# Half of layer 1's shared-expert units moved into the drain of its attention, with a new order inside the attention rounds and one block for layer 0's dispatch and experts

## The diff under test

1. Layer 0 and layer 1 rounds: the output transpose of sequence `i-2` and the two copies of it come first in their steps; layer 0's last quarter of attention times values moves from step 1 to step 0; one Newton step of the root-mean-square moves behind the row maxima of step 7, and the second half of a scaling from step 0 to step 1.
2. Layer 0: `dispatch` writes into the block of `expert_blocks`, with no barrier between them.
3. Layer 1: `shared_units` is a function that both `attention` and `finish` call. Units 0 to 3 are placed in the drain rounds, units 4 to 7 stay in `finish`. A unit's down projection goes to the two PSUM banks of its up projections, so two units are in flight in banks 0 to 3, which the scores used.
4. Layer 1: experts 26 to 31 are loaded by SP's queue in `attention`, the other 26 in two transfers after all tokens are placed. TensorE waits for the weights after its first two block transposes.

```diff
+NU = 2 * NBLK
+LATE_EXPERTS = 26
...
+    unit_pe, unit_act, unit_dve = {}, {}, {}
+    if front is not None:
+        unit_pe = {(B + 1, 0): [("up", 0)], (B + 1, 2): [("up", 1)], (B + 1, 3): [("down", 0)], (B + 1, 5): [("down", 1)],
+                   (B + 1, 7): [("up", 2)], (B + 2, 1): [("up", 3)], (B + 2, 2): [("down", 2)], (B + 2, 6): [("down", 3)]}
+        unit_act = {(B + 1, 1): 0, (B + 1, 3): 1, (B + 2, 0): 2, (B + 2, 2): 3}
+        unit_dve = {(B + 1, 1): [("keep", 0)], (B + 1, 3): [("keep", 1)], (B + 1, 4): [("add", 0)], (B + 1, 6): [("add", 1)],
+                    (B + 2, 0): [("keep", 2)], (B + 2, 2): [("keep", 3)], (B + 2, 3): [("add", 2)], (B + 2, 7): [("add", 3)]}
+        front["units_begun"] = 4
...
+                    if j == 0 and multi and live(i - 2):
+                        attend(i - 2, QUADS - 1)
                     if live(i - 1):
                         shifted_scores(i - 1, j)
                     if j == 0 and live(i + 1):
                         proj_v(i + 1)
-                    if j == 1 and live(i - 2):
+                    if j == 1 and not multi and live(i - 2):
                         attend(i - 2, QUADS - 1)
...
+                    if j == 3 and live(i - 2):
+                        out_transpose(i - 2)
                     if j == 4 and live(i + 2):
                         proj_qk(i + 2, 1)
...
                         for n in group_slots[j]:
                             proj_group(i + 1, n)
-                    if j == 3 and live(i - 2):
-                        out_transpose(i - 2)
...
+                    for name, u in unit_pe.get((i, j), []):
+                        if u == 0 and name == "up":
+                            pe.wait_ge(shared_loaded, 16)
+                            pe.wait_ge(exp_done, PAIRS * B)
+                            pe.wait_ge(max_done, PAIRS * B)
+                        front["units"][name](pe, u)
...
+                    if j == 4 and live(i - 2):
+                        out_hi(i - 2)
                     done = i if j == 0 else i + 1
...
-                    if j == 4 and live(i - 2):
-                        out_hi(i - 2)
...
+                    if j == 4 and live(i - 2):
+                        out_lo(i - 2)
                     if live(i):
                         maxima(i, j)
...
                         scale_qk(i + 1, 0)
-                        scale_qk(i + 1, 1)
                     if j == 7 and live(i):
                         stack_maxima(i)
+                    if j == 7 and live(i + 2):
+                        rms_first(i + 2)
+                    if j == 1 and live(i + 1):
+                        scale_qk(i + 1, 1)
...
-                    if j == 4 and live(i - 2):
-                        out_lo(i - 2)
...
                 sp.dma_start(front["ws"][:], front["w_shared"].rearrange("h p n -> p h n")).then_inc(shared_loaded, 16)
+                sp.dma_start(env["wres"][:, LATE_EXPERTS:], front["w_experts"][LATE_EXPERTS:].rearrange("e p n -> p e n")
+                             ).then_inc(front["wres_loaded"], 16)
...
+def shared_units(nc, env, make_sem, psum, ctx, ws, xT):
+    x = env["x"]
+    U1, U2, D = 0, P, 4 * P
...
+    def up(pe, u):
+        blk, half = divmod(u, 2)
+        p, tokens = u % 2, slice(blk * BLK, (blk + 1) * BLK)
+        wait(pe, added, u - 1)
+        for at, bank, done in ((U1, 2 * p, a_ps), (U2, 2 * p + 1, b_ps)):
+            for c in range(FC):
+                last = nc.tensor.matmul(psum[:, bank], ws[:, half, 2 * c * P + at:2 * c * P + at + P],
+                                        xT[:, c, tokens], start=c == 0, stop=c == FC - 1)
+            last.then_inc(done, 1)
+
+    def silu(act, u):
+        act.wait_ge(a_ps, u + 1)
+        wait(act, hid_done, u - 1)
+        nc.scalar.activation(act_out[u % 2][:], psum[:, 2 * (u % 2)], ACT.Silu).then_inc(act_done, 1)
+
+    def keep(dve, u):
+        dve.wait_ge(act_done, u + 1)
+        dve.wait_ge(b_ps, u + 1)
+        wait(dve, down_ps, u - 1)
+        nc.vector.tensor_tensor(hid[u % 2][:], psum[:, 2 * (u % 2) + 1], act_out[u % 2][:], ALU.mult).then_inc(hid_done, 1)
+
+    def down(pe, u):
+        p = u % 2
+        pe.wait_ge(hid_done, u + 1)
+        for q in range(TPB):
+            last = nc.tensor.matmul(psum[:, 2 * p + q // 2, (q % 2) * H:(q % 2 + 1) * H], hid[p][:, q * P:(q + 1) * P],
+                                    ws[:, u % 2, D:D + H], start=q % 2 == 0, stop=True, skip_group_check=True)
+        last.then_inc(down_ps, 1)
+
+    def add(dve, u):
+        dve.wait_ge(down_ps, u + 1)
+        wait(dve, added, u)
+        nc.vector.tensor_tensor(tiles(u), psum[:, 2 * (u % 2):2 * (u % 2) + 2], tiles(u), ALU.add).then_inc(added, 1)
...
             sp.wait_ge(placed, B)
+            for q in range(2):
+                part = slice(q * LATE_EXPERTS // 2, (q + 1) * LATE_EXPERTS // 2)
                 sp.dma_start(wres[:, part], w_all[part].rearrange("e p n -> p e n")).then_inc(wres_loaded, 16)
...
-            if front is not None:
-                pe.wait_ge(front["tab_done"], 1)
-                pe.wait_ge(front["wres_loaded"], 64)
+            pe.wait_ge(begun["tab_done"], 1)
             turn(0)
             turn(1)
+            pe.wait_ge(begun["wres_loaded"], begun["wres_count"])
+            if front is not None:
+                pe.wait_ge(front["units"]["added"], NU)
...
-            dispatch(nc, env, 0, moe[0], dram[0], shared)
-            with stage(nc, "s1_") as alone:
-                expert_blocks(nc, env, 0, dram[0], alone)
+            with ExitStack() as keep, stage(nc, "s1_") as joined:
+                begun = dispatch(nc, env, 0, moe[0], dram[0], joined, keep, shared)
+                expert_blocks(nc, env, 0, dram[0], joined, begun)
```

More of the change, by code:

```diff
@@ L959, in _ @@
                         ln_apply(i + 3)
+                    if (i, j) in unit_act:
+                        front["units"]["silu"](act, unit_act[i, j])
         @block.vector
@@ L1004, in rms_rstd, with rms_first @@
                                                    ALU.mult, ALU.add))
+            def rms_first(s):
+                if not multi:
+                    return
+                v_, g, step = (a[:].rearrange("p t h -> p (t h)") for a in (ss_eps, rs, rs_step))
                 rms_steps(g, step, v_, 1)
@@ L1271, in _ @@
                         moe_apply(m)
+                    for name, u in unit_dve.get((i, j), []):
+                        front["units"][name](dve, u)
             dve.wait_ge(out_added, B)
@@ L1485, in dispatch, with sb, sem @@
     U1, U2, D = 0, P, 4 * P
-    with semaphores(nc) as make_sem, ExitStack() as ctx:
+    make_sem, psum, block = shared_stage
+    def sb(name, shape, dt=F32):
+        return ctx.enter_context(nc.sbuf_tensor(pre + name, shape, dt))
+    def sem(name):
+        return make_sem(pre + name)
+    ws = sb("ws", [P, 2, WCOLS])
+    scores = sb("scores", [P, NT, E])
+    chosen_r = sb("chosen_r", [P, NT, E], F32R)
+    order = [sb(f"order{i}", [P, NT, PAD + E]) for i in range(2)]
+    place = sb("place", [P, NT, E])
@@ new lines, in dispatch @@
+    place_top = sb("place_top", [P, NT, 8])
+    place_at = sb("place_at", [P, NT, 8], I32)
+    count_i = sb("count_i", [E, 1], I32)
+    blocks_i = sb("blocks_i", [E, 1], I32)
+    blocks = sb("blocks", [E, 1])
+    first_block = sb("first_block", [E, 1])
+    end_block = sb("end_block", [E, 1])
+    last_row = sb("last_row", [E, 1])
+    owned = sb("owned", [E, NB])
+    start = sb("start", [E, NB])
+    lists = sb("lists", [E, 2 * NB])
+    ones = sb("ones", [E, P])
+    act_out = [sb(f"act_out{i}", [P, BLK]) for i in range(2)]
@@ new lines, in dispatch @@
+    hid = [sb(f"hid{i}", [P, BLK]) for i in range(2)]
+    ps_a, ps_b = [psum[:, i] for i in range(2)], [psum[:, 2 + i] for i in range(2)]
+    ps_d = psum[:, 4:6].rearrange("p b (t n) -> p (b t) n", n=H)
+    ps_l, ps_r = psum[:, 6], psum[:, 7]
+    shared_loaded = sem("shared_loaded")
+    wres_loaded = sem("wres_loaded")
+    shifted = sem("shifted")
+    scored = sem("scored")
+    chosen_done = sem("chosen_done")
+    rank_ps = sem("rank_ps")
+    count_ps = sem("count_ps")
+    blocks_done = sem("blocks_done")
@@ new lines, in dispatch @@
+    first_ps = sem("first_ps")
+    lists_done = sem("lists_done")
+    tab_ps = sem("tab_ps")
+    tab_done = sem("tab_done")
+    rows_done = sem("rows_done")
+    placed = sem("placed")
+    scattered = [sem(f"scattered{i}") for i in range(2)]
+    a_ps = sem("a_ps")
+    b_ps = sem("b_ps")
+    act_done = sem("act_done")
+    hid_done = sem("hid_done")
+    down_ps = sem("down_ps")
+    added = sem("added")
+    chain = Chain(sem("chain"), 1000)
+    front = {"wres_loaded": wres_loaded, "wres_count": 64, "tab_done": tab_done, "scattered": scattered}
@@ new lines, in _ @@
+    @block.sync
+    def _(sp):
+        sp.dma_start(ws[:], w_shared.rearrange("h p n -> p h n")).then_inc(shared_loaded, 16)
+        for q in range(4):
```

(199 more changed lines are left out.)

230 lines of the change are left out of this document (27 added, 203 removed).

## What the kernel has to compute

```python
def _L0_ffn_ref(x, ...):            # 16 experts, the best 2 of each token, one shared expert of 256 hidden
    logits = flat @ router_w.T
    ...
    out = sum(combine[:, e] * ((silu(flat @ Wu[e]) * (flat @ Wg[e])) @ Wd[e]))
    out = out + silu(flat @ Su[s]) * (flat @ Sg[s]) @ Sd[s]

def _moe_forward(hidden_states, ...):   # layer 1: 32 experts in 8 groups, the best 4 groups, the best 8 experts
    scores = sigmoid(x @ router_w)
    ...
    down = ragged_dot(silu(gate) * up, w_down, group_sizes)
    routed = (down[unsort].reshape(T, K, H) * tkw[..., None]).sum(axis=1)
    shared = silu(x @ sw_gate) * (x @ sw_up) @ sw_down
    return (routed + shared).reshape(hidden_states.shape)
```

## The kernel as it stood

| what | value |
|---|---|
| time, median of 3 (lowest, highest) | 1165.24 us (1162.85, 1166.61) |
| the profiled execution's own time, its span | 1174.96 us, 1172.5 us |
| granted TensorE clock, mean of the profiled execution | 0.839 |
| busy in the span: PE, DVE, POOL, ACT | 902.0, 697.6, 623.9, 463.6 us |
| 100 to 180 us (layer 0's rounds): PE busy, DVE busy, granted clock | 65.89, 69.31 us of 80, 0.89 |
| 700 to 760 us (end of layer 1's rounds, drain): PE busy, POOL busy, granted clock | 52.73, 49.47 us of 60, 0.61 |
| 480 to 776 us | layer 1's attention with the front of its experts |
| 776 to 835 us | `finish`: shared units on PE, the last scatters on POOL |
| 776.22 us | first issue of the load of layer 1's 32 experts, four of 3072 KB |

### Profiler output for the unedited kernel

The page is one execution under the profiler, slowest core; times in us unless marked ns, Lnnn a source line. Parts: engine busy times, 40 slices in busy tenths (PEclk is TensorE's granted clock), DMA queues, the critical chain, the costliest instruction groups (busy, mean ns, idle before and its releaser), DMA issues.

```text
span 1172.5 us, 22081 instructions
## 1 busy us (share of the span) xinstructions
PE 902.0 (77%) x5927; PEld 696.9 (59%) x5927; DVE 697.6 (60%) x2692; ACT 463.6 (40%) x1172; POOL 623.9 (53%) x870
## 2 busy tenths in 40 slices
PE   1578878888596994279888888869599999999900
PEld 1456666667354883256666565635487888878700
DVE  4788888865532554557677765543254555545468
ACT  2446656654111441246655444211144444444300
POOL 3656656523162553345548888765365665555500
PEclk9769889998797998558888777569799999999955
DMA  7500000000633553200002222269455555545287
GB/s 230 193 2 1 1 1 1 1 3 1 256 107 105 154 143 104 90 1 2 2 13 80 79 97 97 107 238 388 136 175 159 178 178 163 165 143 168 69 327 317
DMA packets 72789, 136.97 MB, mean 117 GB/s; under 512 B 13102, under 2 KB 51421, under 8 KB 70624
## 3 DMA queue, kind: packets, MB, share of 16 engines
q1 hardware_dynamic: 51840, 85.15, 22.3%
q0 software_dynamic: 17632, 46.73, 11.2%
q10 hardware_dynamic: 3200, 3.70, 0.9%
HBM read 79.15 MB, written 62.39 MB: 121 GB/s over the span
## 4 chain that ended last, share of the span: by engine, by line
issue 30%; PE 22%; DVE 4%; SPq 1%; DMA 1%; POOL 0%; another core or an unknown queue 0%; ACT 0%; POOLq 0%; ACTq 0%; DVEq 0%
PE s_psum L1967 12%; PE s_psum L1980 6%; PE s_psum L1959 3%; DVE f_rows L2067 2%; DVE f_xT L2067 2%; PE s_psum L1975 2%; SPq L1771 1%; DVE x L2070 1%; DMA f_rows<-parts 0%; POOL parts L2077 0%; DMA e_xg<-rows 0%; DMA parts<-e_y,e_dest 0%; ACT e_hT L2016 0%; SPq L66 0%
## 5 line engine op out<-in xcount | busy, mean ns | idle before, releaser
L2077 POOL DMA_INDIRECT parts<-e_y,e_dest x206 | 202.9, 985 | 176.9 <-issue 100.5
L1967 PE MATMUL s_psum<-wres,e_xT 128*128 x824 | 216.6, 386 | 0.0
L1377 POOL TENSOR_SCALAR_AFFINE_SELECT a_probs<-a_probs 128x256 f32<-128x256 f32 x256 | 109.1, 451 | 125.7 <-ACT a_probs L852 125.2
L1967 PEld LDWEIGHTS s_psum<-wres,e_xT 128*128 128x128 f32 x824 | 158.5, 194 | 23.6 <-issue 2.1
L1463 POOL DMA_INDIRECT rows<-f_rows,f_place_at x128 | 125.4, 980 | 46.1 <-issue 27.6
L852 ACT ACTIVATE a_probs<-s_psum 128x768 f32<-128x768 f32 x128 | 104.7, 818 | 73.4 <-PE s_psum L619 71.5
L1980 PE MATMUL s_psum<-wres,e_hT 128*128 x412 | 125.0, 385 | 8.5 <-ACT e_hT L2016 7.3
L2040 DVE TENSOR_TENSOR e_hid<-e_act_out,s_psum 128x128 f32<-128x128 f32 x206 | 59.4, 288 | 118.6 <-PE s_psum L1975 52.7
L2011 ACT ACTIVATE e_act_out<-s_psum 128x128 f32<-128x128 f32 x206 | 57.2, 278 | 181.1 <-issue 103.4
L1049 DVE CUSTOM_DVE_ANT_0 a_masked<-s_psum,a_ahead 128x128 f32<-128x128 f32 (+1 forms) x256 | 76.1, 353 | 50.9 <-PE s_psum L595 50.0
L2049 DVE TENSOR_SCALAR e_y<-s_psum,e_xg 128x256 f32<-128x256 f32 x206 | 99.6, 483 | 1.0 <-issue 1.0
(11 more groups left out here) (298 smaller groups left out, 2035.9 us busy)
## 6 DMA issues: line engine op xcount, KB each, us to landing
e_xg<-rows SPq DMA_DIRECT2D x159, 160.0 KB
wres<-in_experts SPq DMA_DIRECT2D x4, 3072.0 KB
f_rows<-parts SPq DMA_DIRECT2D x8, 1024.0 KB, 7.1
f_xT<-parts SPq DMA_DIRECT2D x8, 1024.0 KB, 7.3
e_xg<-rows SPq DMA_DIRECT2D x47, 144.0 KB
wres<-in_experts SPq DMA_DIRECT2D x4, 1536.0 KB
rows<-empty SPq DMA_DIRECT2D x1, 5120.0 KB, 24.0
e_yk<-parts SPq DMA_DIRECT2D x16, 256.0 KB, 2.7
```

Of the source, the lines that this page charges most:

```text
L1377: last = nc.gpsimd.affine_select(out=diagonal[:, :, a], in_=diagonal[:, :, a], compare_op=ALU.is_ge, fill=0.0, base=0, pattern=[[0, 2], [1 ...
L1967: last = nc.tensor.matmul(ps_u[b % 2][:, 0:2 * P], xT[b % 2][:, c * P:(c + 1) * P], wres[:, ds(e, 1), 2 * c * P:2 * (c + 1) * P].rearrange ...
L2077: nc.gpsimd.indirect_dma_start(out=parts[:, :], out_offset=bass.IndirectOffsetOnAxis(ap=dest[b % NY][:], axis=0), in_=y[b % NY][:], in_off ...
```

## Expected

It took VectorE to hold TensorE in layer 0's rounds and POOL's scatters, not the shared units, to end layer 1's finish. Minus 9, minus 3, minus 4, plus 8 made 8 us faster, 1157 us, range 1143 to 1169.

## Timing with the edit

| kernel | median us (lowest, highest) | runs |
|---|---|---|
| before | 1167.51 (1160.58, 1172.61) | 16 |
| the change | 1156.24 (1149.30, 1161.34) | 16 |

The account below looks back on a forecast made before the run.

Parts of the forecast that it names:

- Layer 0's rounds, minus 9: Layer 0's rounds: about half of TensorE's 17.9 us of waits for row maxima and output transpose copy gone, minus 9 us.
- Layer 1's rounds, minus 3: Layer 1's rounds: only the earlier output transpose helps there, an estimated minus 3 us.
- Joined blocks in layer 0, minus 4: Layer 0, last scatter to first block load, a 6.5 us gap: joining the blocks brings minus 4 us.
- Units in layer 1's drain, plus 8: Layer 1's drain and finish: units delay POOL's chain by about 11 us, early expert loads give 3 back; plus 8.
- The way to a slower kernel: Layer 1's drain stays at low clock, units push POOL back 19 us, rounds exchange waits; near 1174 us; slower 0.20.

Follow-up runs that it names:

- the second profile of before: The kernel before, unchanged, profiled again: 1166.62 us, span 1164.9 us.

## Review

### Why the prediction held as a sum, and where its terms were wrong

The prediction was 1157 us, 8 us less than before; the change took 1156.24 us, 0.9917 of the kernel before (0.9895 to 0.9939), about 10 us less. The main cause is the output transpose of sequence `i-2` and its two copies, brought to the front of their steps in both attentions: in the kernel before, that part alone gave a ratio of 0.9843 (0.9758 to 0.9927), and the change with the old order of the rounds gave 0.9998 (0.9961 to 1.0034). In the profiles most of the gain lies in layer 1's rounds, 186.92 us against 190.75 and 195.96, and most of that is shorter busy time of TensorE. That the sum came out is luck: terms that were too large and too small cancelled.

- **Layer 0's rounds, minus 9.** The prediction took half of 17.9 us of waits as gone, three quarters of them waits for the row maxima that the moved Newton step was to shorten. This is the step that failed: it counted a shorter wait as time gained. Inside the rounds these two waits fell from 16.2 us to 4.9, by more than was counted, but other waits grew by 5.7 us, and rounds and drain became only 2.2 and 3.6 us shorter than in two profiles of the kernel before. The term also sat on the wrong move. The Newton step, the scaling and the attention piece moved alone gave 0.9980 (0.9943 to 1.0017). They cut the wait for the maxima from 11.7 us to 5.0, but TensorE then waited 5.5 us for the yT copy instead of 2.5, and longer for the residual addition; the waits fell by 4.7 us in all, and in the one profile of that kernel TensorE's busy time grew by as much, from 153.6 us to 158.5, at a lower clock.
- **Layer 1's rounds, minus 3.** The wait for the copy of the output transpose fell from 3.9 us to 0.6, which is the 3 us that was counted. But other waits grew here too: all of them come to 24.8 us, against 22.8 in the second profile of before. The rounds became 3.8 and 9.0 us shorter than in the two profiles of before, so the term was too small, and its mechanism explains little of it: TensorE's idle time was 24.9 us, against 26.4 and 23.7. What fell was its busy time, 162.0 us against 164.4 and 172.2 for the same matmuls; in the second comparison the granted clock is 0.81 against 0.77, and 7.1 of the 9.0 us lie in one round, where it is 0.87 against 0.64. What raises the clock is not shown: four kernels with the transpose brought forward had 0.81 to 0.83, but the first profile of before has 0.82 with the old order.
- **Joined blocks in layer 0, minus 4.** The last scatter to the first block load went from 7.47 us to 3.83, minus 3.6. This step held in that gap; the stage around it became 1.1 and 2.9 us shorter, and the joined blocks were not run by themselves.
- **Units in layer 1's drain, plus 8.** The mechanism held: POOL's scatters set the end of the finish, and they wait for a layer norm that now stands behind two units. Its parts were off. POOL waited 8.32 us for the norm and 1.77 before, so 6.5 us more, not 11: the two units took 12.6 us of TensorE, the low end of what was counted, and its clock rose, so that the short matmuls around them ran faster (the router's eight took 1.08 us instead of 1.91). The early load of six experts was credited with 3 us; from that norm to the last scatter POOL took 68.7 us with it, or 67.5 with all units in the finish, against 70.0 and 68.5 in the two profiles of before. So at most 2.5 us of it can be seen, and this part was not run by itself. With all units back in the finish the kernel took 1147.94 us, 0.9852 (0.9815 to 0.9889), so the units in the drain cost about 7.6 us against leaving them there.
- **The way to a slower kernel** was a drain that stays at the low clock. It did not happen: between 745 and 760 us the granted clock was 1.00.

POOL's wait shows an order that nothing overtakes: 13 scatters of sequence 5, whose places were known, stood behind the norm and did not start for 8.32 us. The Trainium skill says so in "PSUM — Partial Sum Buffer", section "Engine vs sequencer instructions": ScalarE's, VectorE's and GpSimd's queues are strictly first in, first out. The trace agrees, with 8.32 us of an idle POOL.

### What to carry to other kernels

In a software pipeline written step by step, put first in its step the item whose result goes through the most engines before it is needed again: here a transpose, a copy on ScalarE and a copy on VectorE. Here that part alone brought no less than the whole order. Moving work later on an engine that is itself the one waited for hands part of the wait to other items; look at all waits of the stage together and at TensorE's busy time beside them, not at the one wait that shrinks. Before work is moved into an idle stretch, find the queue that ends the stage, and see whether anything on its path comes behind the moved work.

### What the runs showed of the hardware

TensorE's clock can stay low while the engine is busy. In the drain without units it was busy for 12.45 of 15 us at a granted clock of 0.50, the level of 1.2 GHz; with the units among the short matmuls it was busy for 14.22 us at 1.00, the level of 2.4 GHz (windows of the kernel before, then of the new one, below). With the new order and all units back in the finish it was again busy for 12.45 of 15 us at 0.50, so the units made the difference:

```profile
745.00:760.00 15.00, 12.45 (x60) 9.51 (x52) 8.77 (x45) 3.49 (x8) 11.27 (x15) 0.50 0.30 111
```

```profile
745.00:760.00 15.00, 14.22 (x64) 9.34 (x62) 9.61 (x37) 5.23 (x8) 5.17 (x6) 1.00 0.19 68
```

The rise came during the first up, eight matmuls of 512 columns, which took 5.12 us where the next took 3.60; so 12.6 us of units delayed the norm by only 6.5.

One execution can hold many microseconds that no other has. In the first profile of the kernel before, 12 of the 159 blocks of layer 1's experts took 1.8 to 4.9 us instead of 1.625, together 13.5 us late; TensorE waited for ScalarE's copy, and ScalarE once for something that the profile only calls remote (total us, times, longest us):

```profile
PE s_psum L1980 <- ACT e_hT L2016: 6.2, 5, 2.5
```

```profile
ACT e_xT L2006 <- remote: 2.5, 1, 2.5
```

In seven other profiles, the same kernel's second one among them, these blocks were at most 0.4 us late in all. What held ScalarE is open.

The silus in the drain make ScalarE change its table beside the exponential. A load took 1.28 us in the trace, and the Trainium skill's "ScalarE: Activation LUTs", section "What ACT_TABLE_LOAD costs", measures about 1283 ns for the load; the trace agrees. None of these loads is what POOL's norm waited for.
